# Three changes in the engine schedules of a five-layer attention kernel: ScalarE's order, a GpSimd wait, two roundings on VectorE

### What does this kernel compute?

```python
# layer 1 (L1), self-attention: softmax over 56 keys, 16 heads of 8
s = jnp.einsum('bqhd,bkhd->bhqk', q, k) * scale
p = jax.nn.softmax(s, axis=-1)
return jnp.einsum('bhqk,bkhd->bqhd', p, v)

# layer 3 (L3), self- and cross-attention, 8 bits
def _fq(x, delta, zp, n_bits):
    xi = _round_ste(x / delta) + zp
    xq = jnp.clip(xi, 0.0, 2.0 ** n_bits - 1.0)
    return (xq - zp) * delta
...
k = (ctx @ wk).reshape(b, m, H, DH).transpose(0, 2, 1, 3)
v = (ctx @ wv).reshape(b, m, H, DH).transpose(0, 2, 1, 3)
sim = jnp.einsum('bhid,bhjd->bhij', _fq(q, dq, 128.0, 8), _fq(k, dk, 128.0, 8)) * SCALE
attn = jax.nn.softmax(sim, axis=-1)
out = jnp.einsum('bhij,bhjd->bhid', _fq(attn, dw, 0.0, 8), _fq(v, dv, 128.0, 8))
```

### Which lines change?

In the float self-attention ScalarE copies the turned weights one step earlier, behind the copies of queries and tokens, and makes the exponential of a pair in the pair's own step instead of the next one. In the quantised self-attention GpSimd no longer waits for a pair's finished weights before it spreads keys. In the quantised cross-attention the last two of six roundings of a projected piece are made by VectorE at the end of its step instead of by ScalarE; VectorE computes the product with the reciprocal step plus the rounding constant in one operation.

```diff
@@ self_attention, ScalarE
                 def step(n, p, live):
-                    if live(2):
-                        for a in range(2):
-                            act.wait_ge(p_turned, 2 * n - 3 + a)
-                            if a == 0 and live(4):
-                                act.wait_ge(o_done, n - 3)
-                            act.activation(pt[p][:, 4 * a:4 * a + 4, :].rearrange("p j q -> p (j q)"),
-                                           tp[0:KK, a, :], ACT.Copy).then_inc(p_copied, 1)
                     if live(0):
...
                     if live(1):
-                        act.wait_ge(s_shifted, n)
-                        if live(3):
-                            act.wait_ge(p_ready, n - 2)
-                        act.activation(e[1 - p][:, :], shifted[:, :], ACT.Exp, scale=SCALE).then_inc(exped, 1)
-                sweep(act, step, 2, total=PAIRS)
+                        for a in range(2):
+                            act.wait_ge(p_turned, 2 * n - 1 + a)
+                            if a == 0 and live(3):
+                                act.wait_ge(o_done, n - 2)
+                            act.activation(pt[1 - p][:, 4 * a:4 * a + 4, :].rearrange("p j q -> p (j q)"),
+                                           tp[0:KK, a, :], ACT.Copy).then_inc(p_copied, 1)
+                    if live(0):
+                        act.wait_ge(s_shifted, n + 1)
+                        if live(2):
+                            act.wait_ge(p_ready, n - 1)
+                        act.activation(e[p][:, :], shifted[:, :], ACT.Exp, scale=SCALE).then_inc(exped, 1)
+                sweep(act, step, 1, total=PAIRS)
@@ quantised_self_attention, GpSimd
                     if live(2):
                         pool.wait_ge(s_done, n - 1)
-                    if live(3):
-                        pool.wait_ge(p_ready, n - 2)
                     for b in range(2):
@@ quantised_cross_attention
+        ON_VECTOR = (4, 5)
@@ ScalarE
-                        if live(0) and t in PROJECT:
+                        if live(0) and t in PROJECT and PROJECT.index(t) not in ON_VECTOR:
                             k = PROJECT.index(t)
                             i = 6 * n + k
                             act.wait_ge(proj_done, i + 1)
@@ VectorE
                         if made:
                             weights(*item, first)
+                        if live(0) and t in PROJECT and PROJECT.index(t) in ON_VECTOR:
+                            k = PROJECT.index(t)
+                            i = 6 * n + k
+                            dve.wait_ge(proj_done, i + 1)
+                            dve.wait_ge(proj_clamped, i - 1)
+                            dve.tensor_scalar(rounded[k % 2][0:KP, :], pp[0:KP, 0:512], m.rdelta[0:KP, 6:7],
+                                              ROUND, ALU.mult, ALU.add).then_inc(proj_rounded, 1)
```

### What did one profiled run look like?

How to read it: one execution, slowest core, us unless ns; L and a number is a source line. 1 busy time by engine, 2 the same in 40 slices (tenths; PEclk the granted TensorE clock), 3 DMA queues, 4 the chain that set the end, 5 groups by cost and what they waited for, 6 DMA issues and landing times. The chain is left out here.

```text
span 2238.7 us, 57548 instructions
## 1 busy us (share of the span) xinstructions
PE 1898.1 (85%) x19877; PEld 1285.1 (57%) x19877; DVE 1539.0 (69%) x2708; ACT 1349.6 (60%) x2399; POOL 1006.1 (45%) x1183
## 2 busy tenths in 40 slices
PE   4888667689999999999987778655799999999988
PEld 3877334246666666666653445333466666666653
DVE  4899678666666666666642323597388888888884
ACT  2555233346666666676643333432699999999963
POOL 1333064054545545445400000152588888888840
PEclk7999788789999999999988899755799999999999
DMA  7777100033333333333201999000111111111100
GB/s 195 246 245 238 33 1 0 28 82 93 89 85 86 98 88 89 87 86 99 71 22 53 279 282 266 1 0 1 56 43 41 41 41 50 46 41 41 41 1 17
DMA packets 64287, 190.38 MB, mean 85 GB/s; under 512 B 19886, under 2 KB 27295, under 8 KB 64223
## 3 DMA queue, kind: packets, MB, share of 16 engines
q1 hardware_dynamic: 59614, 164.95, 26.4%
q0 software_dynamic: 4608, 24.58, 2.8%
HBM read 127.13 MB, written 25.49 MB: 68 GB/s over the span
## 5 line engine op out<-in xcount | busy, mean ns | idle before, releaser
L1249 DVE TENSOR_REDUCE c_part<-c_mxp 128x1 f32<-128x500 f32 x672 | 428.8, 677 | 211.5 <-PE c_mxp L1129 211.3
L1197 ACT ACTIVATE c_e<-c_stp 125x896 f32<-125x896 f32 x384 | 349.3, 917 | 167.6 <-PE c_stp L1143 166.2
L1891 ACT ACTIVATE c_e<-c_sp,alpha 128x750 f32<-128x750 f32 x448 | 392.2, 893 | 17.8 <-PE c_sp L1836 17.8
L1129 PE MATMUL c_mxp<-c_kh,c_qb 128*128 128x500 f16 x672 | 254.5, 381 | 7.1 <-DVE c_part L1249 3.7
L1927 DVE TENSOR_SCALAR c_ph<-c_e,c_inv 128x1500 f16<-128x1500 f32 x224 | 248.4, 1109 | 0.1
L1913 DVE TENSOR_SCALAR c_pt<-c_tp 125x768 bf16<-125x768 f16 x448 | 244.7, 549 | 4.0 <-issue 2.2
L1849 PE MATMUL c_tp<-ident_h,c_ph 128*128 128x128 f16 x2688 | 224.2, 220 | 17.1 <-DVE c_pt L1913 15.5
L1849 PEld LDWEIGHTS c_tp<-ident_h,c_ph 128*128 128x128 f16 x2688 | 178.0, 98 | 102.6 <-DVE c_pt L1913 57.2
L1836 PE MATMUL c_sp<-c_ki,c_qb 128*128 128x375 bf16 x896 | 218.8, 326 | 12.8 <-ACT c_e L1891 11.5
L1143 PE MATMUL c_stp<-c_qs,c_ks 103*128 103x224 f16 x1536 | 210.2, 259 | 2.5 <-ACT c_e L1197 2.5
L1143 PEld LDWEIGHTS c_stp<-c_qs,c_ks 103*128 103x128 f16 x1536 | 147.2, 98 | 71.9 <-issue 20.3
(11 more groups left out here) (276 smaller groups left out, 3624.7 us busy)
## 6 DMA issues: line engine op xcount, KB each, us to landing
c_ct<-ctx_turned SPq DMA_DIRECT2D x64, 750.0 KB
ctx_turned<-l_ct POOLq DMA_DIRECT2D x32, 750.0 KB, 4.1
c_ks<-c_kh SPq DMA_DIRECT2D x256, 93.8 KB
f_ct<-ctx_turned SPq DMA_DIRECT2D x32, 750.0 KB
l_cn<-in_ctx SPq DMA_DIRECT2D x32, 672.0 KB
f_cn<-in_ctx SPq DMA_DIRECT2D x32, 672.0 KB
c_ks<-c_kl SPq DMA_DIRECT2D x128, 93.8 KB
l_cn<-in_ctx SPq DMA_DIRECT2D x32, 78.0 KB
```

What stands on the lines that cost most here:

```text
L1129: pe.matmul(mxp[:, (PIECES * p + s) % 2, 0:500], qh[p][:, 128 * (s // 3):128 * (s // 3) + 128], kh[p][:, 500 * (s % 3):500 * (s % 3) + 500 ...
L1197: act.activation(e[:, j % (2 * GROUP), :].rearrange("p (a c) -> p a c", a=2), stp[0:KP, 2 * (j % 2):2 * (j % 2) + 2, 0:448], ACT.Exp, scal ...
L1249: dve.reduce_max(part[:, s // 3, s % 3:s % 3 + 1], mxp[:, (PIECES * p + s) % 2, 0:500], axis=AX.X).then_inc(piece_max, 1)
L1891: act.activation(e[t % E_BUFFERS][:, HALF * h:HALF * h + HALF] .rearrange("p (k c) -> p k c", k=2), sp_[:, 2 * h:2 * h + 2, 0:375], ACT.Ex ...
```

### How fast was the old version?

| | |
|---|---|
| median of 3 runs | 2240.33 us (2239.25 to 2244.68) |
| profiled execution: its own time, its span | 2240.33 us, 2238.7 us |
| TensorE (PE) busy | 1898.1 us, 85% |
| VectorE (DVE) busy | 1539.0 us, 69% |
| ScalarE (ACT) busy | 1349.6 us, 60% |
| GpSimd (POOL) busy | 1006.1 us, 45% |
| mean granted TensorE clock | 0.915 of full speed |

### What happened to the run time?

Slower: a run takes 0.80% more time than it did.

The changed kernel took 2256.37 us (median of 9 runs, 2247.63 to 2264.33), the kernel before beside it 2239.25 us (9 runs, 2234.57 to 2244.98). The ratio is 1.0080, 95% interval 1.0062 to 1.0096: slower by 0.8%. The profiled execution has a span of 2252.8 us where it was 2238.7 us.

The account below looks back on a forecast made before the run. Bounds: TensorE where ScalarE's roundings leave the cross-attention, VectorE in both self-attentions. 2240 + 1 - 8 + 17 = 2250 us, forecast as 2248 us because the last term was least sure; range 2226 to 2266 us.

Parts of the forecast that it names:

- The cross-attention, counted at +1 us: Quantised cross-attention: ScalarE gains nothing as TensorE sets the pace; VectorE's 1.3 us per element fits its idle time; +1 us.
- The quantised self-attention, counted at +17 us: Quantised self-attention: earlier key spread lands on normalisation and rounding, one wait for each half; 1.2 us times 14 pairs, +17 us.
- the loss of 1.2 us per pair: Quantised self-attention: waits of 1.4 to 3 us per pair instead of 1.4, counted as 1.2 us for 14 pairs.
- The float self-attention, counted at -8 us: Float self-attention: exponential starts when the shift ends, later key spread stops stretching the normalisation; -10 us, counted as -8 us.
- The slow TensorE clock: Float self-attention: a slow clock may eat some of the -10 us gain, so -8 us was counted.
- 15 times 0.3 plus 7 times 0.87: Float self-attention: 15 pairs save 0.3 us by the earlier exponential, 7 lose a 0.87 us normalisation stretch; given as -10 us.
- the rival's 2218 us: Quantised self-attention: earlier spread slips between VectorE's operations, pair 5.0 instead of 6.2 us; with float gain 2218 us; faster 0.33.

### Why the total came out and one of its terms did not

The forecast was 2248 us (2226 to 2266 us), from a sum of 2250 us; measured were 2256.37 us. The direction was right and the size fell short. Of the three terms one, the cross-attention, was wrong in its mechanism; the other two were right in direction and off in size.

**The cross-attention, counted at +1 us, cost 15.9 us. This is the largest part of the measured loss.** An element of this stage has seven steps. The change moved to VectorE the roundings 4 and 5 (of 0 to 5), which stand in the sixth and the seventh step; what cost was rounding 4, which there comes ahead of the weights of the seventh step and pushes them, and GpSimd's work behind them, back. Times of the stage run from its first to its last scores. The prediction said that the two roundings leave ScalarE where TensorE sets the pace, so that nothing comes back. That held: with rounding 5 alone moved nothing came back (ratio 1.0008), and in the changed kernel ScalarE's wait for scores at the start of an element was 1.65 us where it had been 0.28 us. It then said that VectorE takes 1.3 us more per element and already idles that long behind GpSimd. This is the step that failed: it set an amount of work against an amount of idle time, and didn't ask who waits for the rounding. The amount would have fitted: in the changed kernel VectorE still stood idle 1.3 us per element. Rounding 5 alone on VectorE cost nothing that the interval shows (1.0008, 0.9988 to 1.0028). With another 0.67 us of multiplications right behind it, which makes nearly the whole added work, the ratio was 1.0017 (1.0001 to 1.0034) and the stage took 569.6 us, where it took 569.1 us without them. Rounding 4 alone cost all of it: 1.0061 (1.0045 to 1.0078), the stage 583.8 us instead of 567.6 us.

By what path, the traces show in two places. In the changed kernel TensorE's last projection waits for the single PSUM bank that rounding 4 frees, and comes 0.75 us after the last turning instead of 0.33 us; the seventh step grew from 3.14 to 3.61 us, and the weighing, GpSimd's clip that waits for it, and GpSimd's query spread follow as much later. But with both roundings on VectorE and the weighing put ahead of that projection the wait was gone, the step 3.07 us long, and the stage as slow as before that repair, 584.9 us. There the seventh step's weights, pushed back by rounding 4, ran beside GpSimd's clip of a value piece and stretched it from 0.62 to 1.39 us. Behind that clip stands the query spread, behind or beside the spread the next totals and weights, and behind these the copy that TensorE waits for in the third step. So two paths of nearly the same length run from rounding 4 to the next element's third step, and each alone is enough to bring the period from 17.9 to about 18.5 us. Both pass the end of that clip: counted from the seventh step's first scores it came at 3.56 us in the kernel before, and at 4.05 us in the changed kernel and in the one with the weighing first alike (medians). That rounding 4 in front of these weights is the cause was shown by seven runs: the five that had it there were 0.4 to 1.0% slower, the two that hadn't 0.1 and 0.2%. That the path goes through GpSimd's clip is read from the traces and was not tried by itself, nor was other work of VectorE put in the place of rounding 4: whether the late result counts, or only the pushed-back weights, stays open.

**The quantised self-attention, counted at +17 us, cost 10.1 us.** The mechanism was right in the main: without GpSimd's wait the spread of keys starts when scores end, and lands on VectorE's operations that it disturbs instead of on a reduction and a PSUM copy. With the wait taken out alone the ratio was 1.0044 (1.0027 to 1.0061) and the stage took 161.5 us instead of 150.7 us; the rounding of the weights went from 0.63 to 1.99 us in 11 of 16 pairs. The mis-sized term was the loss of 1.2 us per pair: measured 10.1 us over 15 intervals between pairs, 0.7 us. The prediction had the normalisation wait too. In the trace it keeps 1.08 us; it starts 0.02 or 0.24 us after one of the two halves of the spread, and that half takes 2.64 or 2.87 us instead of 1.69 us. What waits is the rounding in every pair of the middle of the stage, and the values in one pair of two (2.25 instead of 0.72 us). In return the 1.4 us that the old placing cost came back.

The Trainium skill, "SBUF — State Buffer", section "Who interferes with whom", says that a VectorE instruction with two SBUF inputs, or in a mode that uses both ports, contends with GpSimd for a shared pair, and that whoever issues first holds it for the whole instruction. The trace agrees in what collides: the values (two SBUF inputs) were stretched, GpSimd's two halves grew from 3.33 to 4.68 us in sum, and the reductions kept their 1.07 us. The rounding, with one input, was stretched too; that it runs in such a mode no run here tests. The order of the recorded starts doesn't tell who waits: the normalisation, with two SBUF inputs, started just behind a half of the spread, and the half waited.

**The float self-attention, counted at -8 us, gave 11.2 us.** The prediction had the exponential start with the end of the shift, and the key spread start later, off the normalisation. Both are in the trace: the normalisation took 1.09 us in every pair where eight of 16 had taken 1.96 us or more, which is 7 us of the gain, and the first scores to the next stage took 124.4 us instead of 135.6 us. With that part of the change alone the ratio was 0.9954 (0.9939 to 0.9970). The slow TensorE clock, for which 2 us had been held back, took none: from 300 to 395 us the granted clock was 0.93 of full speed after and 0.84 before. How little this stage hangs on it shows a run with its float stage unchanged, at 0.79 in the same window: 135.2 us for the stretch that took 135.6 us at 0.84.

So the sum came within 7 us of the time because errors of both signs met, and that is luck: the cross-attention was 15 us too low, the quantised self-attention 7 us and the float one 3 us too high. Two small slips changed nothing: 15 times 0.3 plus 7 times 0.87 is 10.6 us where it says 10, and the rival's 2218 us is 2216 us by the prediction's own terms.

### What carries over to other kernels?

Idle time of an engine pays for added work only if, between the new work and the idle time, no engine on the critical chain waits for a result that the new work pushes back. Before moving an operation to an engine with a gap, list the operation's consumers (the buffer that it frees, the engine that waits for its result) and ask when the new engine will reach it. Test the move one operation at a time; here one of two equal operations was free and the other cost 0.6%. And where a wait looks superfluous, look at what runs beside the operation that it holds back: it may be what keeps two engines apart, and both paid when it went.

### What did the runs show that was not expected?

Removing TensorE's new wait for the PSUM bank (0.42 us per element) by putting the last weighing ahead of the last projection gave nothing back: the element's period stayed at 18.5 us and the waiting moved to the next element's second and third steps, behind another engine. And work added to VectorE at the end of an element, 1.4 us in a period of 17.9 us in which it was busy 87% already, left the stage within 2 us of its 567.6 us, while half of that work, started 1.9 to 2.6 us earlier, made it 16 to 22 us longer.
